# Attention pipeline: the value products of both halves moved behind the score products of steps 7 and 2

**Trace summary.** One profiled execution on the slowest core, in us unless ns is written; L12 is line 12 of the kernel. 1 busy time (PEld: TensorE's weight loads), 2 busy tenths in 40 slices (PEclk: granted clock), 3 DMA queues, 4 the chain that ended last, 5 costly groups with the idle time before them and its releaser, 6 DMA issues.

```text
span 295.4 us, 4583 instructions
## 1 busy us (share of the span) xinstructions
PE 279.7 (95%) x1346; PEld 207.0 (70%) x1346; DVE 187.0 (63%) x317; ACT 191.5 (65%) x302; POOL 121.2 (41%) x186
## 2 busy tenths in 40 slices
PE   8598988999988998999999999999999999999996
PEld 6374544555536676878888888888888888888885
DVE  2988976887756887184653653653653653657953
ACT  3477976787876554487657657657657657659820
POOL 2765896565334163263323323323323323323620
PEclk9689999999999999999999999999999999999999
DMA  5910000000003001554443443443443444590103
GB/s 172 247 60 2 1 2 0 2 0 0 0 2 93 15 0 53 180 200 177 134 174 119 141 152 132 142 164 120 142 163 121 142 159 125 158 343 33 57 0 142
DMA packets 16574, 30.05 MB, mean 102 GB/s; under 512 B 2384, under 2 KB 11472, under 8 KB 16432
## 3 DMA queue, kind: packets, MB, share of 16 engines
q1 hardware_dynamic: 16416, 29.69, 30.8%
q10 hardware_dynamic: 144, 0.20, 0.2%
HBM read 28.70 MB, written 1.18 MB: 101 GB/s over the span
## 4 chain that ended last, share of the span: by engine, by line
PE 75%; DVE 12%; issue 4%; POOL 4%; ACT 3%; DMA 1%; POOLq 0%; ACTq 0%; DVEq 0%
PE ps L487 27%; PE ps L514 26%; PE ps L386 5%; PE ps L355 4%; PE ps L375 3%; DVE shift L949 3%; PE ps L523 3%; DMA x_all<-x_in 1%; PE ps L336 1%; ACT probs L651 1%; PE ps L532 1%; DVE xn L908 1%; POOL w_lo L1283 1%; POOL q_lo L1317 1%; PE ps L364 1%
## 5 line engine op out<-in xcount | busy, mean ns | idle before, releaser
L1174 DVE TENSOR_TENSOR act<-probs,gate_bc 128x1024 f32<-128x1024 f32 x28 | 34.7, 1241 | 73.7 <-ACT probs L714 66.1
L1283 POOL TENSOR_TENSOR w_lo<-w_raw,w_hi 128x256 fp32r<-128x256 f32 x32 | 31.7, 991 | 59.5 <-ACT w_hi L692 59.5
L1289 POOL TENSOR_TENSOR w_lo<-w_raw,w_hi 128x256 fp32r<-128x256 f32 x34 | 30.0, 883 | 52.7 <-ACT w_hi L701 49.7
L487 PE MATMUL ps<-xT_hi,w_hi 128*128 128x512 f32 x128 | 51.0, 398 | 0.6 <-POOL w_lo L1283 0.6
L487 PE MATMUL ps<-xT_lo,w_hi 128*128 128x512 f32 x128 | 50.7, 396 | 0.0
L487 PE MATMUL ps<-xT_hi,w_lo 128*128 128x512 f32 x128 | 50.6, 395 | 0.0
L1183 DVE TENSOR_TENSOR act_lo<-act,act_hi 128x1024 fp32r<-128x1024 f32 x29 | 50.1, 1726 | 0.0
L949 DVE TENSOR_REDUCE shift<-ps 128x4 f32<-128x512 f32 x64 | 42.6, 681 | 10.1 <-PE ps L355 9.4
L514 PE MATMUL ps<-act_hi,w_hi 128*128 128x512 f32 x120 | 47.0, 392 | 0.0
L514 PE MATMUL ps<-act_lo,w_hi 128*128 128x512 f32 x120 | 47.1, 392 | 0.0
L514 PE MATMUL ps<-act_hi,w_lo 128*128 128x512 f32 x120 | 46.7, 389 | 0.0
(11 more groups left out here) (159 smaller groups left out, 405.4 us busy)
## 6 DMA issues: line engine op xcount, KB each, us to landing
gate_bc<-gate_scratch SPq DMA_DIRECT2D x28, 512.0 KB, 3.5
w_raw<-w_in SPq DMA_DIRECT2D x68, 128.0 KB, 2.1
v_all<-v_in SPq DMA_DIRECT2D x1, 1024.0 KB, 9.6
krep<-gate_scratch SPq DMA_DIRECT2D x2, 512.0 KB, 4.9
k_parts<-gate_scratch SPq DMA_DIRECT2D x2, 512.0 KB, 8.2
x_all<-x_in SPq DMA_DIRECT2D x1, 768.0 KB, 4.9
out<-x_all SPq DMA_DIRECT2D x3, 256.0 KB, 2.1
krep<-krep_in SPq DMA_DIRECT2D x4, 144.0 KB
```

Source lines behind the costliest of these rows:

```text
L487: last = pe.matmul(ps[:, bank, :], w[:, c, :], xt[:, c, toks], start=k == 0, stop=k == 3 * C - 1)
L1174: dve.tensor_tensor(act[p][:, :], hid[:, slot, :], gates, ALU.mult).then_inc(act_done, 1)
L1283: pool.tensor_tensor(lo[:, :, :], w1_raw[j % 2][:, :, :], hi[:, :, :].bitcast(F32), ALU.subtract) \
```

**Old kernel.**

- three runs: 297.51 us median (295.97 to 297.88)
- profiled execution: 297.23 us, its span 295.4 us
- granted TensorE clock, mean: 0.988
- TensorE busy: 279.7 us (95%)
- VectorE busy: 187.0 us (63%)
- ScalarE busy: 191.5 us (65%)
- GpSimd busy: 121.2 us (41%)
- value products (L386) in the chain that ended last: 5%
- score products (L355), shifted ones (L375), maxima (L949) there: 4%, 4%, 3%
- feed-forward products (L487, L514) there: 27%, 26%

**Reference program.**

```python
def _L0_xattn_ref(q, k, v):            # q: layernorm(x), 8 x 128 x 256; k = v = ctx_512, 8 x 128 x 64
    H, KV = 32, 8; D = 8; G = 4; scale = sqrt(8)
    qh = q.reshape(B, S, KV, G, D).transpose(0, 2, 3, 1, 4)
    kh = k.reshape(B, S, KV, D).transpose(0, 2, 1, 3)
    vh = v.reshape(B, S, KV, D).transpose(0, 2, 1, 3)
    scores = jnp.einsum('bkgsd,bktd->bkgst', qh, kh) / scale
    weights = jax.nn.softmax(scores, axis=-1)
    out = jnp.einsum('bkgst,bktd->bkgsd', weights, vh)
    return out.transpose(0, 3, 1, 2, 4).reshape(B, S, E)

def _L0_ffn_ref(...):                  # 1024 tokens, width 256
    idx, w = _route(xf, Wr, br)        # sigmoid router: 4 of 8 groups, 6 of 32 experts, weights x 2.5
    gate = zeros((T, 32)).at[rows, idx].add(w)
    moe = sum over e of gate[:, e] * (square(relu(xf @ W1[e].T)) @ W2[e].T)      # all 32 experts
    return square(relu(xf @ Ws1.T)) @ Ws2.T + moe

x = x + _L0_xattn_ref(_layernorm(x), ctx_512, ctx_512)
x = x + _L0_ffn_ref(_layernorm(x), Wr, br, W1, W2, Ws1, Ws2)
```

**Modification.** On TensorE, `values(b - 1, half 0)` moves from behind the products of n = 6 to behind those of n = 7, and `values(b - 2, half 1)` from n = 1 to n = 2, behind the turned shift. The turn of the value sums is written ahead of score product 4, which is the place behind shifted product 3 where it stood. On ScalarE the copy of the value sums moves behind the exponential of n = 2 and the shift copy. On VectorE reciprocal and division each move one maximum later, and on GpSimd the copy of the values for a batch moves behind the next batch's queries. After the loop, in the last batch, half 1 of the batch before moves from n = 1 to n = 2 likewise.

```diff
--- before.py
+++ after.py
@@ -400,6 +400,8 @@
 
                 b, p = 2 * i + step, step % 2
                 for n in range(KV):
+                    if late and n == 4:
+                        turn_values(b - 2)
                     scores(b, p, n)
                     if not back:
                         keep_clock(1)
@@ -407,18 +409,16 @@
                         shifted_scores(b - 1, 1 - p, n)
                     if n == 1:
                         queries(b, p, 1)
-                    if late and n == 1:
-                        values(b - 2, p, 1)
                     if back and n == 2:
                         turn_shift(b - 1, 1)
-                    if late and n == 3:
-                        turn_values(b - 2)
+                    if late and n == 2:
+                        values(b - 2, p, 1)
                     if n == KV - 2:
                         if more:
                             queries(b + 1, 1 - p, 0)
                         turn_shift(b, 0)
-                        if back:
-                            values(b - 1, 1 - p, 0)
+                    if back and n == KV - 1:
+                        values(b - 1, 1 - p, 0)
 
             def keep_clock(count):
 
@@ -538,10 +538,9 @@
             last_b = B - 1
             for n in range(KV):
                 shifted_scores(last_b, 1, n)
-                if n == 1:
-                    values(last_b - 1, 0, 1)
                 if n == 2:
                     turn_shift(last_b, 1)
+                    values(last_b - 1, 0, 1)
                 if n == 3:
                     turn_values(last_b - 1)
                 if n == 6:
@@ -667,10 +666,10 @@
                 b, p = 2 * i + step, step % 2
                 weights_of(b - 1, range(0, 2))
                 copy_queries(b, p, 1)
+                weights_of(b - 1, range(2, 3))
+                copy_shift(b - 1, 1 - p)
                 if late:
                     values_of(b - 2)
-                weights_of(b - 1, range(2, 3))
-                copy_shift(b - 1, 1 - p)
                 weights_of(b - 1, range(3, 4))
                 if guess:
                     guess_of(2, 1, slice(0, B // 2))
@@ -793,9 +792,9 @@
                    .then_inc(logitT_ready, 1)
 
             weights_of(B - 1, range(0, 2))
-            values_of(B - 2)
             weights_of(B - 1, range(2, 3))
             copy_shift(B - 1, 1)
+            values_of(B - 2)
             weights_of(B - 1, range(3, KV))
             xT_hi_of(0)
             xT_hi_of(1)
@@ -1041,9 +1040,9 @@
                 b, p = 2 * i + step, step % 2
                 for n in range(KV):
                     maxima(b, p, n)
-                    if late and n == 3:
+                    if late and n == 4:
                         denominators(b - 2)
-                    if late and n == 4:
+                    if late and n == 5:
                         divide(b - 2)
                     if n == 6:
                         copy_shift(b, p)
@@ -1351,10 +1350,10 @@
 
                 b, p = 2 * i + step, step % 2
                 split_shift(b - 1, 1)
-                values(b, p)
                 if first:
                     q_lo_of(2)
                 queries(b + 1, 1 - p)
+                values(b, p)
                 keys(b + 1, 1 - p, 0)
                 split_shift(b, 0)
                 residual(b - 2)
```

**Forecast.** No engine is full in the attention loop; the loop through ScalarE sets the step. Six late steps add 0.6 us, the first steps about cancel and the tail is even, giving 298.0 us, range 296.0 to 299.7 us.

**Effect.** Run time went up by 0.98%.

Six runs of the changed kernel gave a median of 299.62 us (298.84 to 299.96), and six of the kernel before, the three given above among them, 296.45 us (295.84 to 297.88). The ratio is 1.0098, with a 95% interval of 1.0076 to 1.0119: slower by about 3 us (3.2 between the medians, 2.9 by the ratio). The profiled execution took 299.79 us, its span is 298.0 us against 295.4, and its mean granted clock 0.983 against 0.988.

The account below looks back on a forecast made before the run.

Parts of the forecast that it names:

- The ScalarE chain sets the later steps: Attention loop: the loop through ScalarE, six operations of 0.55 to 0.60 us, then turn and score product, sets the step.
- ScalarE's own work: Attention loop, one batch step of 8.47 us: ScalarE's own work is about 7.1 us of it.
- The size of that chain's cost: Late steps: the step through ScalarE becomes 8.7 us, 0.2 us worse at most; +0.6 us over six.
- its two terms: Late step: value products' end to shifted product 4, 5.2 to 4.9 us; from there to next end, 3.25 to 3.8.
- The first steps gain about what the later division loses: First steps, where division feeds GpSimd's chain: their gain and the later division's loss about cancel; no separate size given.
- The tail: End of the kernel, after the late steps: even, no gain or loss.
- The rival of a faster kernel: TensorE never stalls at the turn: steps about 8.0 us, six give 3 us, kernel 294.5 us; over 1% faster: chance 0.10.

**Why the prediction was right in its direction and short in its size.**

The main cause of the measured loss is the second half of the value products, which was moved behind the products of key head 2 and the turned shift there, with the copy of its sums behind two more ScalarE operations. At the start of the pipeline that turned shift waits for GpSimd (TensorE was empty for 2.32 us in batch step 3, before 0.88 us), and in every step TensorE then waits for the copied sums. With that half and all that goes with it moved alone the kernel took 301.59 us against 296.67 before (+4.9 us); with the first half moved alone it took 294.58 us (-2.1 us). The sum, +2.8 us, is close to what the whole change measured: 299.62 us against 296.45, a ratio of 1.0098 (1.0076 to 1.0119).

- **The forecast: 298.0 us, 296.0 to 299.7, most likely within 1%.** It held 299.62, 0.08 us inside its upper end, and the ratio of 1.0098 is just inside the 1%, with an interval that reaches beyond it. That was luck in part: the forecast was +0.5 us on 297.51 us, the median of three runs, and six runs put the kernel before at 296.45. Laid on that, the same range ends at 298.6 us, and 299.62 is outside. Forecast were +0.5 us, measured +3.2. The direction was right, the size six times too small.
- **The ScalarE chain sets the later steps: right.** The forecast followed six ScalarE operations from the first exponential to the copy of the value sums, and from there the turn. The chain of the profile after runs there: queries at 60.37, exponential 60.84, shift copy 61.47, value sums 62.08, turn 62.82 us. With the turn alone moved behind the products of key head 4 the later steps fell from 8.54 to 7.79 us and the kernel from 299.62 to 297.04 us. ScalarE's own work, put at 7.1 us of a step, was 6.76 us busy in that step; no term hangs on it.
- **The size of that chain's cost: 0.2 us a step at most, measured 0.12, and its two terms were right.** The three later steps, from the turn of batch 2's value sums to that of batch 5, took 25.62 us against 25.26. From the end of the first half's value products to shifted product 4 the forecast had 4.9 us (before 5.2), measured 4.83; from there to the next such end, with two products more in it, 3.8 us (before 3.25), measured 3.65. This small net number hid two larger ones. Moving the first half alone took 0.25 us off each step (24.52 us for three): its second stretch grew to 3.75 us, but the first fell to 4.40, as VectorE has a maximum to take while the value products hold TensorE. Moving the second half alone put 0.33 us on each step (26.26 us for three).
- **"The first steps gain about what the later division loses": this is the step that failed.** The interval from the turn of batch 0's value sums to that of batch 2 grew from 18.69 to 20.68 us. The chain of GpSimd that TensorE waits for begins with the addition of batch 0's divided sums, and it began 0.77 us later (36.45 against 35.68 us), or 1.58 us later counted from the first turned shift. The forecast had named the later division, but that is at most 0.13 us of it (2.88 us from the turn of the value sums to the addition, before 2.75); the turn itself came 1.45 us later. Nor did the forecast ask what TensorE does while it waits. Before, it did the second half's value products there, and was empty for 0.88 us; after, they stand behind the wait, and it was empty for 2.32 us. With the second half put ahead of that wait in batch steps 2 and 3 alone, the kernel took 297.89 us, 1.7 us less.
- **The clock was not in the forecast.** Behind the 2.32 us the granted clock went to 0.50 (1.2 GHz), and eight value products took 1.55 us instead of 1.06. With eight products of zeros in the empty time it stayed at full, and the kernel took 298.54 us, 1.1 us less. The Trainium skill, page "TensorE: Matmul & The Clock Gate", section "What's actually happening", says that "the default state is throttled, and activity releases the throttle"; the trace agrees, with 0.50 at 44 to 46 us, after the empty stretch, and 1.00 again by 48 us, when products had run without a gap.
- **The way to the turn of batch 0's value sums grew too**, from 10.64 to 12.09 us behind the first turned shift. In this execution the clock was also at 0.50 from 26 to 29 us, just as in the kernel with the second half moved alone (13.59 us); in the four variants of the changed kernel without it the same interval was 11.0 to 11.3 us. So the change costs some 0.5 us there, and the clock about 1 us, which the 0.81 us shorter start of this execution nearly paid back.
- **The tail: forecast even, measured 0.26 us shorter** (14.46 against 14.72 us), nothing that matters.
- **The rival of a faster kernel (no stall at the turn, 8.0 us a step) was real but not by this change.** It took the turn one pair of products later to get there, and then gave more: 7.79 us a step, and 297.04 us for the kernel, as the wait in batch step 3 (2.31 us) stayed.

What stays open: the second half was always moved together with its orders on ScalarE, VectorE and GpSimd, so what each of these costs by itself isn't known. And with the last key parts of GpSimd's work moved behind the shift split the kernel's runs fell into two groups, with medians of 297.35 us at a mean clock of 0.988 or more and 299.24 us at 0.983. No profile of the slower group was taken, so the place of its low clock isn't known.

**What to carry to other kernels.**

Work that an in-order engine can do at once belongs ahead of a wait, not behind it: the value products cost nothing while TensorE waited for GpSimd, and 1.0 us plus, in the changed kernel, a slow clock behind that wait. When a change moves two things, price each by itself, and the first steps of a pipeline apart from the steady ones; here -2.1 and +4.9 us lay under some +3. When a copy is moved later on one engine, move its consumer later as well: here moving the turn behind one more pair of products gave 2.6 us.

**What the runs showed of the hardware that was not expected.**

- The granted clock fell to 0.50 behind an empty TensorE of 2.32 us (changed kernel), and to 0.57 on the mean of 42 to 46 us behind one of 2.31 us (the turn moved as well), but not behind one of 1.90 us (second half moved alone, 1.00 at 44 to 46 us); with 1.34 us and then 0.87 us more (second half ahead of the turned shift in batch steps 2 and 3) it was low from about 44 us in the profiled run, while eight of ten runs of that kernel had a higher mean clock than the profiled one. The length of one gap alone doesn't tell it.
- In the two kernels with a low clock at 26 to 29 us (the changed one and the one with the second half moved alone) the stretch from 0 to 20 us had a mean clock of 0.91; in the six without it, the kernel before among them, 0.83. An early rise of the clock and a low stretch later came together, though the programs are the same up to 25 us. TensorE's wait just ahead, 0.75 us, was also there in the kernel before, whose clock stayed at 1.00. Why it fell was not tested.
- Runs of one kernel differ in steps of about 0.005 to 0.006 in mean clock, and the time goes with it: 297.34 and 299.24 us at 0.994 and 0.983 with the same program (the last key parts moved behind the shift split).
